# Loads by token tiles, weights on ScalarE's ring, and the last two query and key tiles of the first pair rotated on POOL beside the first retention units

### What does this kernel compute?

```python
x = x + tanh(g_xattn[0]) * xattn(layernorm(x), ctx, ctx)   # q = xpos(Q), k = xpos(K)
x = x + tanh(g_ffn[0]) * ffn(layernorm(x))
# xattn: scores = (q @ k^T) * decay_mask[head]; out = scores @ v
# ffn, for blk in range(3):
#   y = h @ W[2*blk]^T + bias + (h @ la^T) @ lb^T
#   y = gelu(layernorm(y) * gamma + beta)
#   h = y @ W[2*blk+1]^T + bias + (y @ la^T) @ lb^T + h
# W = (q / 7.5 - 1) * repeat(scale, 16)
```

### Which lines change?

The loads of x and ctx for slot 0 come in halves of two tiles, between the tables. Weights and scales are issued from ScalarE's ring, after its first evacuations, and the LoRA matrices behind the bias work. VectorE rotates six tiles (FIRST_TILES); tiles 6 and 7 are centred by ScalarE, rotated by POOL and transposed by TensorE within retention units 1 and 2, both into bank 7. The first-layer bias is held on three partitions, split in three bfloat16 parts there, and its parts are moved to their rows by nine small DMAs. The work on the weights is put in other places of the engines' programs, and half of the zeroing of v_pair goes to VectorE.

```diff
+FIRST_TILES = 6
+BIAS_PARTS = 3
 # SyncE
-            load_x(0, 0)
-            load_tables(0, 0)
-            load_ctx(0, 0)
-            load_tables(0, 1)
-            for side in range(2):
-                load_tables(1, side)
+            def load_first(dst, src, half, done):
+                tiles = slice(T // 2 * half, T // 2 * (half + 1))
+                sp.dma_start(dst[:, 0, tiles], src[0][:, tiles]).then_inc(done, 16)
+            for half in range(2):
+                load_first(x, x_v, half, x_in[0] if half else x_first)
+                load_tables(half, 0)
+                load_first(ctx, ctx_v, half, ctx_in[0] if half else ctx_first)
+                load_tables(half, 1)
             load_x(0, 1)
             load_ctx(0, 1)
-            sp.dma_start(q_int[:, :, :], q_d).then_inc(q_in, 16)
             sp.wait_ge(two_zero, 1)
-            spread_half(0, 0, 0)
-            for k in range(NF):
-                sp.dma_start(w_scale[:, k, :], ...).then_inc(scale_in[k], 16)
-            spread_half(0, 0, 1)
-            spread_queries(0, 1)
+            spread_queries(0, 0)
+            spread_half(0, 1, 0)
+            sp.wait_ge(rows_zero, 1)
+            sp.wait_ge(bias_rounded, BIAS_PARTS)
+            for j in range(BIAS_PARTS):
+                for b in range(BLOCKS):
+                    sp.dma_start(bias_rows[PAIR_W * j:PAIR_W * j + 1, b], bias_parts[b:b + 1, j]).then_inc(bias_set, 16)
+            spread_half(0, 1, 1)
 # POOL
                 for d in range(2):
                     inverse_std(p, ln_event(0, 0, d))
+                    if p == 0:
+                        scale_w2(d)
                 if p == 0:
                     scale_w2(BLOCKS - 1)
-                    for b in range(BLOCKS - 1):
-                        w2_less_high(b)
...
                 inverse_std(p, ln_event(0, 1, 0))
-                if more:
-                    prepare_k(p + 1, 0, 0 if p == 0 else 1)
+                if p == 0:
+                    w2_less_high(0)
+                elif more:
+                    prepare_k(p + 1, 0, 1)
                 inverse_std(p, ln_event(0, 1, 1))
+                if p == 0:
+                    w2_less_high(1)
...
                 if more:
-                    for t in range(1 if p == 0 else 2, 3):
+                    for t in range(0 if p == 0 else 2, 3):
                         prepare_k(p + 1, 0, t)
...
-            for s in range(SLOTS):
-                gate_rows(0, s)
+            gate_rows(0, 0)
+            for t in (2, 3):
+                prepare_k(0, 1, t)
+                prepare_q(0, 1, t)
+            gate_rows(0, 1)
             for k in range(NF):
                 pool.wait_ge(scale_in[k], 16)
             for b in range(BLOCKS):
                 scale_weight(2 * b, w1_scaled)
-            for b in range(BLOCKS - 1):
-                bias_less_row(b)
-                scale_w2(b)
 # ScalarE
             def prepare_beside_first(u):
-                if u == 0:
-                    spread_values(0, 1)
-                if u in (2, 4):
-                    act.wait_ge(bias_rest, u // 2)
-                    bias_part(u // 2)
-                if u in (3, 5):
-                    centre_w1((u - 3) // 2)
-                if u in (4, 5, 6):
-                    split_w2(u - 4)
+                if u < 2:
+                    spread_values(0, 1, range(u, u + 1))
+                if u in (2, 3):
+                    evacuate_qk(0, FIRST_TILES + u - 2, bank[7])
+                if 2 <= u < 2 + BLOCKS:
+                    dequantise(2 * u - 3)
+                if u >= UNITS - 2:
+                    centre_w1(u - UNITS + 2)
+                    split_w2(u - UNITS + 2)
...
-            for u in range(UNITS):
+            for u in range(FIRST_TILES):
                 evacuate_qk(0, u, bank[6 + u % 2])
+                if u == 0:
+                    act.dma_start(q_int[:, :, :], q_d).then_inc(q_in, 16)
                 if u == 1:
+                    for k in range(NF):
+                        act.dma_start(w_scale[:, k, :], ...).then_inc(scale_in[k], 16)
                     act.wait_ge(v_zero, 1)
-                    spread_values(0, 0)
-                if u in (2, T + 1):
-                    evacuate_lora(u // T)
-                if u in (T, UNITS - 2):
-                    act.wait_ge(q_in, 16)
-                    for l in (0, 2, 4) if u == T else (1, 3, 5):
-                        dequantise(l)
+                    act.wait_ge(ctx_first, 16)
+                if u in (1, 2):
+                    spread_values(0, 0, range(u - 1, u))
+                if u == 3:
+                    evacuate_lora(range(2))
+                if u == 4:
+                    evacuate_lora(range(2, LAYERS))
+            centre_queries(0, 1, 2)
+            act.wait_ge(q_in, 16)
+            for l in (0, 2, 4):
+                dequantise(l)
 # VectorE
-                    if p == 0 and 1 <= u < UNITS - 1:
-                        add_lora((u - 1) // NF, (u - 1) % NF)
+                    if p == 0 and u >= UNITS // 2:
+                        add_lora((u - UNITS // 2) // NF, u % NF)
...
+                        if p == 0 and e == 0:
+                            for k in range(NF):
+                                add_lora(BLOCKS - 1, k)
 # TensorE
-                    pe.wait_ge(t_ev, 3 * UNITS * (p + 1))
+                    pe.wait_ge(t_ev, 3 * UNITS * (p + 1) if p else 3 * (FIRST_TILES - 1))
...
+                    if p == 0 and u in (1, 2):
+                        pe.wait_ge(t_ev, 3 * (FIRST_TILES + u - 1))
+                        transpose_qk(0, FIRST_TILES + u - 1, bank[7])
...
-            for u in range(UNITS):
+            for u in range(FIRST_TILES):
...
                 transpose_qk(0, u, bank[6 + u % 2])
-                if u == 1:
+                if u == 2:
                     pe.wait_ge(lora_in, 32)
-                if u in (1, T - 1):
-                    lora_products(u // 2)
+                if u in (2, 3):
+                    lora_products(u - 2)
```

More of the change, by code:

```diff
@@ L32 @@
 QUERY_TILES = 4
-BIAS_ROWS = 65
+FIRST_TILES = 6
+BIAS_PARTS = 3
 LN_EPS = 1e-5
@@ L113, in build @@
         w1_minus_mean = sb("w1_minus_mean", [P, BLOCKS, NF])
-        bias_st = sb("bias_st", [P, BLOCKS, 6])
-        bias_mv = sb("bias_mv", [P, BLOCKS, 2])
+        bias_st = sb("bias_st", [P, 6])
+        bias_mv = sb("bias_mv", [P, 2])
         rs = sb("rs", [P, SLOTS, 2, 2])
@@ L127, in build @@
         q_int = sb("q_int", [P, LAYERS * NF, D], I32)
-        bias_f = zn[0:BIAS_ROWS, 1, 0:BLOCKS, :]
+        bias_f = zn[0:BLOCKS, 0, 0, :]
+        bias_parts = zn[0:BLOCKS, 0, 2:4, :].rearrange("p t d -> p (t d)").bitcast(BF16).rearrange("p (j d) -> p j d", d=D)
         w_scale = shared[:, 0:NF * LAYERS * D].rearrange("p (k o) -> p k o", k=NF)
@@ L133, in lora_sum @@
         def lora_sum(l):
-            return lora_first[:, l] if l < 4 else qr[:, NF * (l - 4):NF * (l - 3), :].rearrange("p a d -> p (a d)")
+            if l < 4:
+                return lora_first[:, l]
+            return u_exact[:, 0] if l == 4 else zn[:, 1, 2:4, :].rearrange("p t d -> p (t d)")
         bank = [es.enter_context(nc.psum_tensor(f"bank{i}", [P, 512], F32)) for i in range(8)]
@@ L254, in prepare_k @@
             def prepare_k(p, s, t):
-                n = UNITS * (p - 1) + T * s + t
+                n = UNITS * p + T * s + t - FIRST_TILES
                 if n == 0:
-                    pool.wait_ge(k_first, 2 * UNITS)
+                    pool.wait_ge(k_first, 2 * FIRST_TILES)
                 pool.wait_ge(ctx_in[s], 16 * p + 16)
@@ L362, in bias_less_row @@
             def bias_less_row(j):
-                pool.wait_ge(bias_set, j + 2)
-                pool.tensor_tensor(bias_f, bias_f, bias_h[:, :, :], ALU.subtract).then_inc(bias_rest, 1)
+                pool.wait_ge(bias_rounded, j + 1)
+                pool.tensor_tensor(bias_f, bias_f, bias_parts[:, j], ALU.add).then_inc(bias_rest, 1)
+            pool.memset(eps[:, :], LN_EPS).then_inc(eps_set, 1)
             pool.memset(minus_half[:, :], -0.5).then_inc(half_set, 1)
             pool.memset(ones[:, :], 1.0).then_inc(ones_set, 1)
-            pool.memset(eps[:, :], LN_EPS).then_inc(eps_set, 1)
             pool.memset(q_two[:, :, :, :, :].rearrange("p s f j n -> p (s f j n)"), 0.0).then_inc(two_zero, 1)
+            for j in range(BIAS_PARTS - 1):
+                bias_less_row(j)
             pool.wait_ge(half_set, 1)
@@ L447, in evacuate_qk @@
                 cols = slice(t * P, (t + 1) * P)
-                act.activation(qT[:, s, :, cols], halves[:, 0:NF], ACT.Copy, scale=-1.0 if p == 0 else 1.0).then_inc(t_ev, 1)
+                act.activation(qT[:, s, :, cols], halves[:, 0:NF], ACT.Copy, scale=-1.0 if p == 0 and u < FIRST_TILES else 1.0).then_inc(t_ev, 1)
                 keys = halves[:, NF:2 * NF].rearrange("p f (c n) -> p f c n", c=NC)
@@ L485, in pair @@
                             act.wait_ge(zn_moved, 16 * SLOTS * p)
+                        elif u == T:
```

(77 more changed lines are left out.)

29 lines of the change are left out of this document (11 added, 18 removed).

### Where does the old version spend its time?

One profiled execution on the slowest core, in us unless ns is written; L12 is line 12 of the kernel. 1 busy time (PEld: TensorE's weight loads), 2 busy tenths in 40 slices (PEclk: granted clock), 3 DMA queues, 4 the chain that ended last, 5 costly groups with the idle time before them and its releaser, 6 DMA issues.

```text
span 373.9 us, 9345 instructions
## 1 busy us (share of the span) xinstructions
PE 341.3 (91%) x3784; PEld 275.7 (74%) x3784; DVE 247.6 (66%) x665; ACT 225.4 (60%) x456; POOL 191.3 (51%) x292
## 2 busy tenths in 40 slices
PE   0696989999999999999999999999999999999993
PEld 0575778777777788777877888777877887877772
DVE  3786498755566777755666786765766786566655
ACT  2887348667887414667888323667878224664570
POOL 4202867797968113787769014887679011412110
PEclk9999699999999999999999999999999999999998
DMA  8976103300100503300100503300100500000003
GB/s 220 373 209 136 43 4 116 114 0 2 34 24 4 166 4 117 112 2 0 45 14 13 159 5 114 114 0 8 45 7 19 153 4 4 0 3 0 0 2 112
DMA packets 20073, 23.36 MB, mean 62 GB/s; under 512 B 1853, under 2 KB 18365, under 8 KB 19902
## 3 DMA queue, kind: packets, MB, share of 16 engines
q1 hardware_dynamic: 19296, 22.03, 19.5%
q10 hardware_dynamic: 734, 0.74, 0.9%
HBM read 14.37 MB, written 4.19 MB: 50 GB/s over the span
## 4 chain that ended last, share of the span: by engine, by line
PE 45%; ACT 20%; DVE 19%; DMA 6%; POOL 5%; issue 2%; SPq 1%; DVEq 0%; ACTq 0%; POOLq 0%
PE bank L852 8%; ACT u_hi L439 6%; DVE u_lo L692 6%; PE bank L908 5%; PE bank L889 5%; DVE st L635 4%; PE bank L873 4%; ACT k_head L451 4%; PE bank L994 4%; DMA q_two<-qT 3%; PE bank L1000 3%; DMA tab<-in_tables 3%; ACT zn L408 3%; ACT bank L439 3%; PE bank L981 3%; PE bank L955 3%
## 5 line engine op out<-in xcount | busy, mean ns | idle before, releaser
L296 POOL TENSOR_TENSOR ve<-mv,eps 128x2 f32<-128x2 f32 x64 | 12.8, 200 | 116.6 <-DVE mv L641 116.3
L408 ACT ACTIVATE zn<-bank,rs 128x256 f32<-128x256 f32 x96 | 40.6, 478 | 31.4 <-POOL rs L298 30.8
L635 DVE BATCH_NORM_STATS2 st<-bank 128x6 f32<-128x256 f32 x96 | 36.3, 420 | 31.6 <-PE bank L963 31.6
L955 PE MATMUL bank<-w,h 128*128 128x256 f32 x192 | 56.5, 380 | 0.0
L692 DVE TENSOR_TENSOR u_lo<-bank,u_hi 128x512 fp32r<-128x512 f32 x48 | 32.6, 686 | 34.8 <-ACT bank L439 34.8
L963 PE MATMUL bank<-w,h 128*128 128x256 f32 x192 | 54.5, 379 | 0.0
L417 ACT ACTIVATE u_exact<-bank 128x256 f32<-128x256 f32 x32 | 12.3, 384 | 65.6 <-PE bank L908 65.6
L664 DVE TENSOR_TENSOR sT<-bank,const 128x512 f32<-128x512 f32 x64 | 43.2, 686 | 13.0 <-PE bank L852 12.7
L298 POOL TENSOR_TENSOR rs<-ve,minus_half 128x2 f32<-128x2 f32 x64 | 45.1, 704 | 5.0
L994 PE MATMUL bank<-u_hi,w_hi 128*128 128x512 f32 x96 | 41.6, 433 | 2.7 <-ACT u_hi L439 2.7
L439 ACT ACTIVATE u_hi<-bank,vec 128x512 fp32r<-128x512 f32 x48 | 34.9, 785 | 10.4 <-PE bank L981 10.3
(11 more groups left out here) (87 smaller groups left out, 674.9 us busy)
## 6 DMA issues: line engine op xcount, KB each, us to landing
x<-in_x SPq DMA_DIRECT2D x8, 512.0 KB, 3.5
ctx<-in_ctx SPq DMA_DIRECT2D x8, 512.0 KB, 4.5
q_two<-qT SPq DMA_DIRECT2D x64, 64.0 KB, 2.0
out<-zn SPq DMA_DIRECT2D x8, 512.0 KB, 3.8
tab<-in_tables SPq DMA_DIRECT2D x4, 512.0 KB, 10.9
q_int<-in_qweights SPq DMA_DIRECT2D x1, 1536.0 KB, 14.8
shared<-in_scales SPq DMA_DIRECT2D x2, 768.0 KB
zn<-in_bias ACTq DMA_DIRECT2D x1, 195.0 KB
```

What stands on the lines that cost most here:

```text
L408: act.activation(zn[:, s, 2 * d + i, :], bank[2 * s + d][:, i * D:(i + 1) * D], ACT.Identity, scale=rs[:, s, d, i:i + 1]).then_inc(zn_read ...
L635: dve.bn_stats(st[:, s, d, i, :], src(s, d, i)).then_inc(ln_st, 1)
L955: pe.matmul(out, hT[s][:, 0, t * P:(t + 1) * P], w1[:, blk, 0, :], start=False, stop=False, skip_group_check=True)
```

### What were the times without the change?

| | |
|---|---|
| time, median of 3 runs | 373.82 us |
| profiled execution: its own time | 375.79 us |
| its span in the profile | 373.9 us |
| TensorE matmul busy | 341.3 us (91%) |
| VectorE, ScalarE, POOL busy | 247.6, 225.4, 191.3 us |
| mean granted TensorE clock | 0.987 |

### What was predicted before the run?

The prediction took the first pair's retention to be bound by its start, with TensorE almost always busy afterwards. It summed 8.7 - 3.9 + 0.9 + 2.3 = 8.0 us gained, giving 365.8 us, range 361.5 to 370.5.

### What happened to the run time?

Slower: a run takes 5.4% more time than it did.

The changed kernel takes 394.74 us (median of 4 runs, 392.02 to 397.49), the kernel before 373.36 us beside it: a ratio of 1.054, 95% interval 1.048 to 1.060. The profiled execution took 395.0 us with a span of 393.2 us, at a mean granted TensorE clock of 0.962 (before: 0.987). TensorE is busy for 342.7 us against 341.3 us, so the work is the same; the 20 us are idle time and time at half clock.

A forecast was written before the change was run, and what follows sets the result against it.

The forecast's parts named there:

- The start: First state matmul of the first pair's retention, at 34.79 us before: forecast to move some 8.7 us earlier, to 26 us.
- The gains in this sum: Before the first state matmul: 3 us from earlier loads, 4.4 us from six VectorE tiles, 2.3 us from dequantisations moved behind.
- sharing the transfer engines with the weights' ring: Loads before the first retention: x and ctx of the second sequence beside the weights' own ring, a loss of about 1 us.
- Kept to the end: After the first pair: the summed gain of 8.0 us stays to the end, as pairs 1 to 3 are unchanged.
- The tiles on POOL: Tiles 6 and 7 in the retention: transposes cost 1 us, TensorE's wait on their one shared bank 1.4 us.
- The weights' work: ScalarE's centring and splitting before the second sequence's normalisation, plus one POOL key rotation before block 1: 1.5 us lost together.
- The wait for q_two: TensorE's wait of 0.92 us for q_two, queued behind weights and scales, was to go: 0.9 us gained.
- The clock: The half-clock stretch behind the q_two wait, costing an estimated 3.5 us, was perhaps to go; 2.3 us of it counted.
- The slow side: POOL late with tiles 6 and 7 or the weights, clock staying low: 378 us; chance of slower 0.06.

### Why was the prediction wrong?

I forecast 365.8 us, 8.0 us less than before; the change took 394.7 us, a ratio of 1.054. The main cause is that the change put three things of the first pair on or before TensorE's path, where they had been off it: the load of the weights beside that of the activations, the rotation of tiles 6 and 7 with all that its result has to pass, and parts of the weights' preparation. Taken back one after another on the changed kernel, they bring the ratio from 1.054 to 1.031 (weights issued later), 1.025 (one rounding placed earlier, a step within the noise here; alone it gave 1.029), 1.009 (the rest of the weights' work moved) and 0.991 (tiles 6 and 7 rotated by VectorE again). What stays then of the change, half-tile loads and a later LoRA load among it, takes 0.9% less than the kernel before (0.986 to 0.995).

- **The start, "8.7 us earlier, at 26 us".** The gains in this sum, 9.7 us, nearly held: the first key product came 2.7 us earlier (3 forecast), and with the weights issued after tiles 3 and 4 the first state matmul did run at 26.9 us, 7.9 us earlier than before. The term that failed is the one for sharing the transfer engines with the weights' ring, "about 1 us": ctx of the second sequence took 26.3 us to land, VectorE stood for 12.9 us, and the first state matmul came at 40.4 us, 5.6 us later than before. Two parts of the change stand behind it by the trace: ScalarE evacuated its first tile earlier and so issued the weights at 12.7 us, and the LoRA matrices, loaded later, passed from 14 to 17 us, just ahead of them. Put on ScalarE's ring in the kernel before, where the issues fall 2 us later and the LoRA matrices have passed by 10 us, the weights cost nothing (ratio 1.000). Which of the two counts for more was not tried.
- **How the collision works.** In the trace's DMA records the quantised weights are 128 packets of 12,288 bytes at 460 ns, the activations packets of 1,024 bytes at 46 ns. From 17 to 20 us ScalarE's ring, with the weights on it, held 97% of the transfer engines' time and moved 1.23 MB, and SyncE's ring, with ctx on it, moved 0.05 MB. The scales, 256 packets of 6,144 bytes, followed from 20.1 to 34.9 us (all transfers together had a DMA share of 0.52 from 25 to 30 us). I had counted bytes against a common rate; that is what failed. That an engine alternates between rings by packets and not by bytes is what the Trainium skill states (DMA: Bandwidth & Descriptors, section Queues, rings and completion order), and the trace agrees in so far as the bytes of the two rings were far from equal. The same page (section Why a DMA increments its semaphore by 16 and not by 1) says that a transfer is spread over the largest number of engines, up to 16, that divides the slowest dimensions of its two sides: for scales read as 8 groups that makes 8. The trace agrees: each of the two scale loads shows eight increments of its semaphore when its data lands (28.5 to 29.9 us and 34.5 to 35.5 us). The semaphore of ctx shows that most of this load was not so late: ten of its sixteen increments had come by 17.6 us, five came from 20.7 to 23.9 us, and VectorE waited for the last one, at 33.2 us. That this last share sat on an engine busy with scales is inferred, and why it fell so far behind the others stays open, since the records do not name a packet's engine.
- **"Kept to the end".** I took TensorE as almost always busy from its first state matmul on, so that an earlier start moves the end. This failed too. With the weights issued later the first state matmul came 13.5 us earlier than in the changed kernel, and the first linear layer only 3.4 us earlier: the retention took 43.2 us against 30.6 us in the kernel before, 27 us of it at the lower clock.
- **The tiles on POOL, "1 us and 1.4 us".** These were the prices for two transposes within the retention and for a wait on their shared bank. The wait for the shared bank was right in kind and size (1.25 us). Missed was the way that tile 7 still had to go: TensorE's transpose in unit 2, ScalarE's evacuation behind its output of unit 3, then transfers into q_two before unit 6; TensorE waited 2.1 to 2.8 us for it. With the rest of the change corrected, the retention took 36.9 us with these tiles in it (8.6 us at the lower clock) and 30.0 us without (3.4 us), for a start only 1.9 us later. So the part gained nothing, and lost 1.9% net.
- **The weights' work, "1.5 us together".** This was the price for ScalarE's centring and splitting before the second sequence's normalisation and for one key rotation more on POOL. It became a row of waits. The rounding of block 2's second-layer weights at the end of the second step kept POOL for 5.8 us, and behind POOL's rotations the inverse deviations came late: step 3 to 4 took 15.1 us, and 8.3 us with the rounding one step earlier. Centring of block 1 ahead of the second sequence's normalised rows cost a wait of 2.5 us, the LoRA sums of block 2 a further 1.6 us. I had looked for added work (the key rotation on POOL) and not for which instruction of an in-order engine now stood in front of which.
- **The wait for q_two, "0.9 us gained".** It was to go, since q_two no longer queues behind the weights and scales on one ring. In the changed kernel the late start hid it. With the weights issued later, TensorE waited 1.7 us for q_two near the start of the retention, 3.9 us with the rounding placed earlier too, and still 1.8 us in the kernel with all three parts taken back, while the scales passed on the other ring (25.5 to 41 us there).
- **The clock, "2.3 us gained".** I expected the stretch at 1.2 GHz to shrink from 6.8 us. It grew to 27.3 us in the first 130 us: 17.1 us from 25.5 us on, behind the stop for ctx (TensorE stood still for the first 9 us of them anyway), 3.4 us behind the wait of 2.36 us for q_two, and 6.8 us from 114.3 us on, within the wait of 3.18 us for the normalised rows. The waits of 1.25, 2.51, 1.62 and 2.48 us were followed by none. In the kernel with all three parts taken back it is 3.4 us.
- **The slow side.** I named it as POOL coming late with the tiles or the weights, at 378 us and a chance of 0.06. The weights did come late through POOL, but the chance and the size were far too low, and the largest single delay, the load of ctx, was not in it.

The gains are not independent. Issuing the weights later is worth 2.3%, rounding earlier 2.5%, both together 2.9%. How much of the 9 us of the second comes from executions in which ctx happened to land earlier (27.8 instead of 33.2 us in the profiled one) stays open; only the 6.7 us between steps 3 and 4 are its own by the trace. For the rest of the weights' work (1.6%), the trace ties 4.1 us between the first linear1 and the first linear2 to the moved pieces; the retention, 6.2 us shorter in that profile, is not traced to one of them. Whether tiles on POOL would pay with a bank of their own and an earlier evacuation was not tried.

### What carries over to other kernels?

Before moving loads to a second ring, ask what else is in flight when they are issued, and with what packet sizes: here weights and scales, 3 MB in large packets, delayed the last share of a small-packet load by some 14 us, although only 0.2 MB of that ring's loads was left when they began; with 0.12 MB left they delayed nothing that was waited for. Moving work off the busiest engine pays only if the whole way of its result, with every in-order engine that it passes, ends before its consumer; and preparation work on an in-order engine belongs behind, not ahead of, the instruction for which TensorE will wait next. An earlier start shifts every issue that hangs on it: check what it then collides with.

### What did the runs show of the hardware?

The two loads of the scales, 768 KB each and read as 8 groups, moved with about half of the transfer engines idle: 138 GB/s from 25 to 30 us, where the same kernel reaches 387 GB/s from 15 to 20 us. Some waits of TensorE within an otherwise dense retention came with a stretch at the lower clock much longer than themselves: with the weights issued late, one of 2.56 us was followed by 13.7 us of it, with a further wait of 1.71 us inside, and one of 2.69 us came with as much. Two others, of 2.50 and 2.40 us, in the feed-forward part of the same kernel, were followed by none, so the cost of a wait cannot be read from its length alone. Of VectorE, the LoRA sum into a weight took 0.41 us with POOL idle and 1.04 us where POOL's w_lo product was already running (1.48 us at worst). But in the kernel before one took 0.41 us with POOL busy throughout, so what decides it is not shown.
